# The first weight matrix of the second experts: loaded per tile by SyncE in place of a ScalarE copy

### Which function is being tuned?

```python
logits = xf @ Wg                                  # xf: 2048 x 256, E = 8, D = H = 256
topv, topi = jax.lax.top_k(logits, 2)
gate_w = jax.nn.softmax(topv, axis=-1)
h = jax.nn.relu(einsum('td,edh->teh', xf, W1) + b1[None])
y = einsum('teh,ehd->ted', h, W2) + b2[None]
y = (y - mu) / sqrt(var + EPS) * gamma[None] + beta[None]      # over D
out = sum(gate_w[:, :, None] * take_along_axis(y, topi), axis=1)
```

### What does the change do?

The ScalarE copy of the tile's matrix goes, and with it the load of all of W1 into SBUF. SyncE loads each tile's 256 KB matrix from DRAM into a ring of four places, each with its own semaphore; a place is loaded again once the first product that read it has ended. The new load stands behind the row load of eight tiles ahead in SyncE's program. The first four matrices are loaded between the first row loads.

```diff
-        w1_t = wm[...][:, 0:2 * DC * H1].rearrange("p (a n) -> p a n", a=2)
+        w1_t = wm[...][:, 0:U * DC * H1].rearrange("p (a n) -> p a n", a=U)
...
# SyncE
+            def load_w1(t, u):
+                e = sp.value_load(et_row[0:1, bass.ds(t, 1)], min_val=0, max_val=E1 - 1)
+                sp.dma_start(w1_t[:, u, :], w1[bass.ds(e, 1), :, :].rearrange("a p n -> (a p) n")).then_inc(adj4_in[u], 16)
...
             for v in range(V):
                 load_x1(v, v)
+                if v < U:
+                    load_w1(v, v)
...
             def expert_loads1(t, c, i):
                 sp.wait_ge(m[1]["tr_done"], t + 1)
                 sp.wait_ge(m[1]["idx_ready"], t + 1)
                 load_x1(t + V, c % V)
+                sp.wait_ge(m[1]["h_done"], t + 1)
+                load_w1(t + U, c % U)
...
             sweep(sp, expert_loads1, NA - V, NA - V, NA - V + (T1 - NA) // V * V, T1 - V, V)
+            for t in range(T1 - V, T1 - U):
+                sp.wait_ge(m[1]["h_done"], t + 1)
+                load_w1(t + U, t % U)
...
# ScalarE
-            act.dma_start(w1_sb[:, :, :], w1.rearrange("e p n -> p e n")).then_inc(s["w1_w2_in"], 16)
...
-            def copy_w1(t, half, reused):
-                e = act.value_load(et_row[0:1, bass.ds(t, 1)], min_val=0, max_val=E1 - 1)
-                if reused:
-                    act.wait_ge(m[1]["h_done"], t - 1)
-                act.activation(w1_t[:, half, :], w1_sb[:, bass.ds(e, 1), :].rearrange("p a n -> p (a n)"), ACT.Copy).then_inc(m[1]["wt_ready"], 1)
...
                 if within(t + 1, T1):
-                    copy_w1(t + 1, (c + 1) % 2, True)
                     copy_x1(t + 1, (c + 1) % 2, True)
...
# TensorE
-            def hidden1(t, u, reused):
+            def hidden1(t, u, reused, turn=0):
...
-                pe.wait_ge(m[1]["wt_ready"], t + 1)
+                pe.wait_ge(adj4_in[u], 16 * (NT // 4) + 16 * turn + 16)
...
-                        last = pe.matmul(..., w1_t[:, half, ...], xT_t[:, half, k, :], ...)
+                        last = pe.matmul(..., w1_t[:, u, ...], xT_t[:, half, k, :], ...)
```

More of the change, by code:

```diff
@@ L161, in build @@
         wm8 = [wm[:, u, :] for u in range(U)] + [w2_rows[:, 3 * D * u:3 * D * (u + 1)] for u in range(U)]
-        w1_t = wm[:, :, :].rearrange("p u n -> p (u n)")[:, 0:2 * DC * H1].rearrange("p (a n) -> p a n", a=2)
+        w1_t = wm[:, :, :].rearrange("p u n -> p (u n)")[:, 0:U * DC * H1].rearrange("p (a n) -> p a n", a=U)
         xn_t = xio[:, 0:2, 0:D]
@@ L274, in build @@
              for l, names in enumerate(("idx_ready tr_done x_ready h_done g_ready y_done y_ready th_ready",
-                                        "tr_done x_ready h_done g_ready y_done y_ready wt_ready var_ready sd_ready idx_ready"))]
+                                        "tr_done x_ready h_done g_ready y_done y_ready var_ready sd_ready idx_ready"))]
         xg_in = [sem(f"xg_in{i}") for i in range(V)]
@@ L814, in sd_y @@
                 act.activation(att[:, u, 0:1], mvl[:, u, 1:2], ACT.Sqrt, bias=eps_sb[:, 0:1]).then_inc(m[1]["sd_ready"], 1)
-            act.wait_ge(s["w1_w2_in"], 32)
+            act.wait_ge(s["w1_w2_in"], 16)
             act.wait_ge(s["const_in"], 16 * CONSTS)
@@ L819, in _ @@
             last = NT - 1
-            copy_w1(0, 0, False)
-            copy_w1(1, 1, False)
             copy_T(2 * NT + last - 1, last - 1, 0, False, late_T[0])
@@ L829, in _ @@
             copy_x1(2, 0, True)
-            copy_w1(2, 0, True)
             copy_T(2 * NT + last, last, 1, False, late_T[1])
@@ L834, in _ @@
             copy_x1(3, 1, True)
-            copy_w1(3, 1, True)
             def expert_step1(t, c, i):
@@ L1700, in hidden1 @@
                     for k in range(DC):
-                        last = pe.matmul(bank[2 + half][:, c * P:(c + 1) * P], w1_t[:, half, k * H1 + c * P:k * H1 + (c + 1) * P], xT_t[:, half, k, :],
+                        last = pe.matmul(bank[2 + half][:, c * P:(c + 1) * P], w1_t[:, u, k * H1 + c * P:k * H1 + (c + 1) * P], xT_t[:, half, k, :],
                                          start=(k == 0), stop=(k == DC - 1))
@@ L1713, in down1 @@
                 pe.matmul(y_banks[u][:, 0:D], ones_b[:, :], b2_rows[:, bass.ds(e, 1), :].rearrange("p a d -> p (a d)"), start=False, stop=True).then_inc(m[1]["y_done"], 1)
-            pe.wait_ge(s["w1_w2_in"], 32)
+            pe.wait_ge(s["w1_w2_in"], 16)
             pe.wait_ge(s["b2_rows_in"], 16)
@@ L1734, in _ @@
             rank(last, last, 1)
-            hidden1(4, 0, True)
+            hidden1(4, 0, True, 1)
             rows_in(5, 5, 0)
@@ L1739, in _ @@
             carry(last, last, 1).then_inc(s["counts_done"], 1)
-            hidden1(5, 1, True)
+            hidden1(5, 1, True, 1)
             rows_in(6, 6, 0)
@@ L1749, in expert_step1 @@
                 if within(t, T1):
-                    hidden1(t, c % U, True)
+                    hidden1(t, c % U, True, 2 * i + c // U)
                 if within(t + 1, T1):
```

### What did one profiled run look like?

How to read it: one execution, slowest core, us unless ns; L and a number is a source line. 1 busy time by engine, 2 the same in 40 slices (tenths; PEclk the granted TensorE clock), 3 DMA queues, 4 the chain that set the end, 5 groups by cost and what they waited for, 6 DMA issues and landing times.

```text
span 703.7 us, 15092 instructions
## 1 busy us (share of the span) xinstructions
PE 643.0 (91%) x3917; PEld 563.4 (80%) x3918; DVE 490.1 (70%) x1338; ACT 329.8 (47%) x691; POOL 333.8 (47%) x514
## 2 busy tenths in 40 slices
PE   1899999999999999979999999999999997799970
PEld 0788888888899999868888888888888886688850
DVE  5788888876555455577488777677786754566678
ACT  5566555412233333237725343443344427487760
POOL 2004888885266566700000355554575426555550
PEclk9999999999999999989999999999999999999995
DMA  9999888992499999582082123222232016344247
GB/s 337 310 277 331 291 262 275 393 379 74 140 321 318 299 300 313 161 285 80 12 307 102 61 76 119 91 90 76 75 122 87 30 46 203 107 116 121 95 159 248
DMA packets 61020, 131.64 MB, mean 187 GB/s; under 512 B 9283, under 2 KB 39255, under 8 KB 54566
## 3 DMA queue, kind: packets, MB, share of 16 engines
q1 hardware_dynamic: 48694, 107.88, 47.2%
q0 software_dynamic: 8016, 16.83, 6.8%
q10 hardware_dynamic: 4256, 6.29, 2.6%
HBM read 88.76 MB, written 45.22 MB: 190 GB/s over the span
## 4 chain that ended last, share of the span: by engine, by line
PE 74%; DVE 13%; issue 5%; POOL 3%; ACT 2%; DMA 1%; DVEq 0%; SPq 0%; ACTq 0%; POOLq 0%
PE bank L1643 14%; PE bank L1638 13%; PE bank L1540 8%; PE bank L1401 8%; PE bank L1701 5%; PE bank L1559 4%; PE bank L1712 3%; PE bank L1534 3%; PE bank L1609 2%; PE bank L1611 2%; PE banks L1474 2%; DVE inc_buf L884 2%; PE bank L1474 2%; DVE xs L1373 2%; POOL pick_k L480 1%
## 5 line engine op out<-in xcount | busy, mean ns | idle before, releaser
L469 POOL COPY mx<-mxr 128x2 f32 (+1 forms) x29 | 27.7, 955 | 219.1 <-DVE ixr L929 218.9
L1643 PE MATMUL bank<-rowsP,inc_buf 128*128 128x257 f32 x512 | 116.5, 380 | 0.0
L1638 PE MATMUL bank<-rowsQ,adj_buf 128*128 128x258 f32 x512 | 115.0, 382 | 0.0
L1401 PE MATMUL bank<-rowsP,inc_buf 128*128 128x257 f32 x480 | 110.6, 382 | 0.0
L1638 PEld LDWEIGHTS bank<-rowsQ,adj_buf 128*128 128x128 f32 x512 | 95.5, 189 | 14.0
L1643 PEld LDWEIGHTS bank<-rowsP,inc_buf 128*128 128x128 f32 x512 | 95.6, 189 | 13.7 <-issue 0.2
L1401 PEld LDWEIGHTS bank<-rowsP,inc_buf 128*128 128x128 f32 x480 | 88.7, 190 | 11.6
L494 POOL DMA_INDIRECT x_dram<-xio,slot x64 | 67.0, 1047 | 29.5 <-issue 22.0
L522 POOL DMA_INDIRECT pairs_dram<-slbc,idx_t x64 | 60.1, 940 | 43.8 <-DVE slbc L1059 29.4
L576 POOL DMA_INDIRECT pairs_dram<-slbc,idx_t x39 | 39.5, 1012 | 31.8 <-DMA pairs_dram<-slbc,idx_t 16.1
L755 ACT ACTIVATE negs<-negs 128x2048 f32<-128x2048 f32 x16 | 30.6, 1911 | 39.0 <-DVE negs L1254 39.0
(11 more groups left out here) (248 smaller groups left out, 1381.7 us busy)
## 6 DMA issues: line engine op xcount, KB each, us to landing
adj_buf<-in_adjb SPq DMA_DIRECT2D x24, 1024.0 KB, 5.1
x_dram<-rowsQ SPq DMA_DIRECT2D x16, 1028.0 KB
wm<-in_moe SPq DMA_DIRECT2D x32, 384.0 KB
w_sb<-in_moe SPq DMA_DIRECT2D x32, 384.0 KB, 5.0
w_sb<-in_adjb SPq DMA_DIRECT2D x8, 1024.0 KB, 7.5
x_dram<-rowsQ SPq DMA_DIRECT2D x8, 771.0 KB, 12.5
xio<-x_dram SPq DMA_DIRECT2D x64, 96.4 KB, 3.4
adj_buf<-x_dram SPq DMA_DIRECT2D x39, 128.5 KB, 2.1
```

The source lines that it names most:

```text
L1401: last = pe.matmul(bank[2 + half][:, 0:D + 1], inc_buf[:, half, j * P:(j + 1) * P], rowsP[:, j, 0:D + 1], start=(j == 0), stop=(j == NT - 1))
L1638: last = pe.matmul(bank[2 + half][:, 0:DA], adj_buf[:, half, j * P:(j + 1) * P], rowsQ[:, j, 0:DA], start=(j == 0), stop=(j == NT - 1))
L1643: last = pe.matmul(bank[half][:, 0:D + 1], inc_buf[:, half, j * P:(j + 1) * P], rowsP[:, j, 0:D + 1], start=(j == 0), stop=(j == NT - 1))
```

### How long did it take before?

| | |
|---|---|
| time, median of 3 (lowest, highest) | 707.48 us (706.62, 707.77) |
| the profiled execution: its time, its span | 705.49 us, 703.7 us |
| mean granted TensorE clock | 0.98 |
| busy over the span: TensorE, VectorE, ScalarE, GpSimd | 643.0, 490.1, 329.8, 333.8 us |
| chain that ended last: TensorE, VectorE | 74%, 13% |
| second experts: first product of tile 0, last matmuls | 583.86 us, about 680 us |

### Faster or slower?

The edit cost 1.2% of the run time.

The changed kernel takes 714.83 us (712.57 to 716.25, 4 runs), against 707.2 us for the kernel before beside it: ratio 1.0117, interval 1.0099 to 1.0135. It is slower by about 7.6 us. The profiled execution took 712.57 us and spans 710.5 us, 6.8 us more than the one of before.

A forecast was written before the change was run, and what follows sets the result against it. The prediction took TensorE to set the pace in the second experts, with SyncE becoming slightly slower. From 707.5 us it added 1.2 (start-up) and 1.5 (SyncE's loop) and took off 0.5 (copies): 709.7 us, range 705.5 to 714.

The forecast's parts named there:

- TensorE sets the pace: Second experts, 620 to 670 us: TensorE is busy practically all the time, at about 2.14 us a tile.
- ScalarE's copies are worth about 0.5 us, 2 at most: Second experts: removing 39 copies of 630 ns wins about 0.06 us a tile, at most 2 us; 0.5 taken.
- SyncE becomes slightly slower than TensorE: SyncE's loop: a second load per tile makes its step about 2.25 us, costing 0 to 4 us, taken as 1.5.
- The matrix of tile 4 comes 1.2 us late: Start-up: the matrix, issued near 595.3 us, lands near 598.5; its product began at 597.30, so about 1.2 us lost.
- the sum: Whole kernel: 707.5 us plus 1.2 for start-up plus 1.5 for SyncE's loop minus 0.5 for copies, 709.7 us.
- the largest steady cost that it allowed, 4 us: SyncE's loop: upper end of the 0 to 4 us cost of the second load per tile.

### Why was the prediction wrong?

The main cause of the slowdown is that a matrix load per tile makes SyncE the slowest engine of the stage. With its row load and its matrix load, each with a read of a number from SBUF and address arithmetic, SyncE needs 2.44 us a tile; TensorE can do one in 2.09. In the steady part, from tile 8 to tile 38, this cost 3.9 of the 6.9 us lost in the traced execution. Behind this limit stands a second, nearly as dear by itself: the 10 MB that the stage now loads slow GpSimd's scatters, which landed 3.6 us after their start instead of 2.5 (medians). Four runs show the pair, each as a ratio to the kernel before; the changed kernel's ratio is 1.0117 (1.0099 to 1.0135):

- The issue made cheap (fixed addresses, full bytes): 1.0087 (1.0064 to 1.0110). The products were back at 65.5 us from tile 8 to tile 38 (65.1 before, 69.0 changed), but the scatters fell behind and the stretch from tile 38's first product to the end grew by 5.2 us.
- The bytes cut to a quarter (addresses still read): 1.0100 (1.0073 to 1.0126). The products stayed slow, 69.4 us; the scatters landed in 2.5 us again.
- Both: 0.9998 (0.9980 to 1.0017). The loss is gone.
- The kernel before with the same bytes loaded beside its work and read by nobody: 1.0085 (1.0051 to 1.0118). The products kept their pace within 0.6 us, the scatters landed in 3.7 us, and the end came later.

Each cut alone gives back little, with an interval that overlaps that of the changed kernel, since the other limit takes over. Both runs with a cheap issue use fixed matrices, so the read of the expert's number and the address arithmetic are taken away together; which of the two costs more wasn't tried.

The Trainium skill, page "Trainium Kernel Development and Optimization", section "Key Constraints", says that DMAs issued from SyncE, ScalarE and GpSimd run on the same 16 DMA engines and that issuing from several only saves issue time. The traces agree: on SyncE's queue the loads that nobody read lengthened the landing of GpSimd's scatters from 2.5 to 3.7 us, and with the later loads moved to ScalarE the products kept a spacing of 2.34 us, since ScalarE then paid for the issue.

The points of the prediction:

- TensorE sets the pace, and ScalarE's copies are worth about 0.5 us, 2 at most: right in kind. With both costs of the loads cut, tile 8 to 38 took 63.9 instead of 65.1 us, so about 1.2 us were there. That is one trace on another chip, not an interval.
- SyncE becomes slightly slower than TensorE, with a step of 2.25 us, at a cost of 1.5 us: the mechanism was right; this term was mis-sized. The step was 2.44 us, 0.35 above TensorE's 2.09: 1.26 for the row load where the prediction had 1.2, and 1.18 for the matrix load where it had 1.05. It spread 21.9 us of waiting over the 23 tiles that waited; the 31 row loads of the loop in the kernel before fill 66.9 us with 21.9 and 5.1 us of waits, so 1.29 us of SyncE's own time each. The lead at tile 13, 5.1 us from issue to product, had sunk to 2.8 us at tile 20, and the steady part lost 3.9 us.
- The matrix of tile 4 comes 1.2 us late: the product of this tile began 2.1 us later, at 599.37 instead of 597.30 us, since the matrix took 4.2 us from issue to product and not 3. By tile 8 the stage was 1.0 us behind, since a spell of slower products (a second product of 1.9 us instead of 1.03), which both kernels have, came at tile 4, after 1.9 us of idleness, and not, as before, behind TensorE's 4.0 us wait ahead of tile 6. In it the granted clock was 0.50 from 601 to 603 us, the lower of its two levels, and 0.54 from 607 to 609 us before.
- What the sum left out: the end, 2.1 us. SyncE issues its last matrix at 675.8 us, then reads 16 numbers, and starts the first group of final loads (2 MB) at 685.5 us, although the scatter that this group waits for had landed at 683.1. Before, the group started at 677.5 us, as soon as that scatter had landed (677.4). The second group waits for the scatter of the third tile from the end, and this one landed after 5.3 us instead of 3.4. Scatters are slow while the first group moves: in the changed kernel those begun at 682.7 and 684.0 us landed after 2.5 us, those begun at 687.2 and 689.0 us after 5.5 and 5.3; in the kernel before, those begun at 680.6 and 682.4 us took 5.8 and 5.0 us, and the one that mattered came later, at 684.1, and took 3.4. That the late group is what delayed it in the changed kernel is a reading of the traces; no run isolated it.
- The bytes were not priced at all. They are not the first limit in the changed kernel, whose products begin as their matrices land, but they are why a cheaper issue did not rescue it.

With the measured terms the sum reads 707.5 + 1.0 + 3.9 + 2.1 = 714.5 us, near the measured 714.83; the terms are those of the traced execution, at 712.57 us the fastest of the four. With the largest steady cost that it allowed, 4 us, the prediction's sum gives 712.2 us. The range ended at 714.0, with no term for the end of the kernel or for the bytes.

### What carries over to other kernels?

Before a load per tile is given to a queue engine, add up that engine's whole step (reads of registers, address arithmetic, waits, issue) and compare it with the bottleneck's period: here 0.35 us too much per tile emptied a ring of four in about a dozen tiles. Then follow the same engine to the end of its program, because whatever it does next starts later too. And when one limit is lifted and little comes back, look for the second one behind it by cutting both at once.

### What was not expected of the hardware?

A load with an address read at run time held SyncE for 1.1 to 1.2 us, one with a fixed address for about 0.4 us (1.16 against 0.39 us from the row load to the matrix load), while the issue instruction itself shows 0.33 and 0.43 us. Sixteen reads of numbers in a row, between the last matrix load at 675.8 and the first final load at 685.5 us, fill 9.4 us with no wait listed, an estimate of 0.6 us each.

A 256 KB load landed in 3.0 us (median) in the steady part, but three such loads issued behind two 1 MB loads on the same queue landed after 10.4, 9.8 and 8.0 us.

A scatter of 128 rows by GpSimd landed 2.5 us after its start (median in the kernel before), 3.3 to 3.7 us with a 256 KB load per tile beside it, and up to 5.5 us in the changed kernel while 2 MB of final loads moved.
